# Expert loop of a vision tower: shrinking distances between its steps, an earlier first eviction, and moved small steps

### What is the reference?

```python
logits = einsum('bsh,he->bse', h, Wr) + br
topk_vals, topk_idx = top_k(logits, 2)
router_scores = softmax(topk_vals)
gu = minimum(einsum('bsh,ehf->bsef', h, Wgu) + bgu, 7.0)
gate, up = gu[..., :I], maximum(gu[..., I:], -7.0)
activated = (up + 1.0) * gate * sigmoid(gate * 1.702)
down = einsum('bsei,eih->bseh', activated, Wd) + bd
output = sum(take(down, topk_idx) * router_scores)
h = layernorm(h + output)
```

### What does the change do?

The four tuples at the top are read by `due` as (distance, first step, steps from which the distance is shorter by one each). The route of part two moves by one step on PE, ACT and DVE. `gates(0)` moves ahead of `norm_apply(4)`. A `Silu` of a constant is placed ahead of `shares(0)`, and POOL waits for the gap of the first route ahead of its last split of weights. The deviations of tiles 0 and 1 (a `Sqrt`) and their results move to fixed steps of the loop, `FIRST_PART_DOWN + 3` and `+ 5`, where `FIRST_PART_DOWN` is 17.

```diff
-        SPREAD = (3, 3, (22, 23))
-        HIDDEN = (4, 4, (23, 24))
-        LO = (4, 4, (23, 24))
-        DOWN = (6, 6, ())
+        SPREAD = (3, 3, (14, 16, 18))
+        HIDDEN = (4, 4, (15, 17, 19))
+        LO = (4, 4, (16, 18, 20))
+        DOWN = (6, 6, (18, 20, 22))
...
             for k in range(PAIRS, PIECES):
+                if k == PIECES - 1:
+                    pool.wait_ge(router, 5)
                 split_lo(k)
...
             deviations(4)
+            act.activation(warm[:], eps[:], ACT.Silu).then_inc(warm_done, 1)
             shares(0)
...
-                if u == 12:
+                if u == 13:
                     route_rounded(1)
...
                 for v in due(u, HIDDEN):
-                    if v == UNITS - 2:
-                        act.wait_ge(mv2_done, 2)
-                        act.activation(std[:, 0:2], mv[:, 0:2, 1], ACT.Sqrt, bias=eps[:]).then_inc(std2_done, 1)
                     hidden_hi(v)
+                if u == FIRST_PART_DOWN + 3:
+                    act.wait_ge(mv2_done, 2)
+                    act.activation(std[:, 0:2], mv[:, 0:2, 1], ACT.Sqrt, bias=eps[:]).then_inc(std2_done, 1)
...
-                if u == 9:
+                if u == 10:
                     shares(1)
...
             choose(0, [2])
+            gates(0)
             norm_apply(4)
             choose(0, [3, 4])
             for u in range(LAST_STEP):
-                if u < UNITS:
+                if 0 < u < UNITS:
                     gates(u)
...
-                if u in (8, 9, 10):
-                    choose(1, [(0, 2, 4)[u - 8]])
+                if u in (9, 10, 11):
+                    choose(1, [(0, 2, 4)[u - 9]])
...
-                if u in (8, 9):
-                    choose(1, [(1, 3)[u - 8]])
-                if u == 10:
+                if u in (9, 10):
+                    choose(1, [(1, 3)[u - 9]])
+                if u == 11:
                     share_out(1)
-                if u == 12:
+                if u == 13:
                     route_rests(1)
...
-            results(0, (0, 1))
+                if u == FIRST_PART_DOWN + 5:
+                    results(0, (0, 1))
...
-                if u in (5, 6, 7):
-                    router_logits(1, (u - 3,))
+                if u in (6, 7, 8):
+                    router_logits(1, (u - 4,))
...
-                if u == 11:
+                if u == 12:
                     routes(1)
```

### Where does the old version spend its time?

How to read it: one execution, slowest core, us unless ns; L and a number is a source line. 1 busy time by engine, 2 the same in 40 slices (tenths; PEclk the granted TensorE clock), 3 DMA queues, 4 the chain that set the end, 5 groups by cost and what they waited for, 6 DMA issues and landing times.

```text
span 126.6 us, 2738 instructions
## 1 busy us (share of the span) xinstructions
PE 114.2 (90%) x955; PEld 107.0 (85%) x955; DVE 98.6 (78%) x244; ACT 72.6 (57%) x167; POOL 87.0 (69%) x93
## 2 busy tenths in 40 slices
PE   6888989999899999999799999899999999996740
PEld 2377978998899999899798999899999999995640
DVE  5989988979967388789979969986568484596771
ACT  4395837836666656877863645466546445568110
POOL 8799956992999857957025976575676577799400
PEclk9999999999999999999999999999999999999998
DMA  3999920016155443000000000000000000000012
GB/s 86 363 397 335 375 76 5 0 29 201 12 165 166 120 114 99 20 5 0 0 0 3 5 3 0 0 0 5 0 0 0 3 5 0 3 0 0 0 62 82
DMA packets 4160, 8.66 MB, mean 68 GB/s; under 512 B 443, under 2 KB 1419, under 8 KB 4147
## 3 DMA queue, kind: packets, MB, share of 16 engines
q1 hardware_dynamic: 4146, 8.50, 20.6%
HBM read 8.04 MB, written 0.45 MB: 67 GB/s over the span
## 4 chain that ended last, share of the span: by engine, by line
PE 58%; DVE 20%; issue 7%; ACT 4%; DMA 3%; POOL 3%; POOLq 1%; SPq 1%; DVEq 1%; ACTq 0%
PE bank L1157 22%; PE bank L1203 10%; PE bank L1019 4%; PE bank L1072 4%; PE bank L1056 4%; DMA we_raw<-w_emb 3%; DVE x_lo L636 3%; PE bank L1097 3%; PE bank L1083 2%; PE bank L1180 2%; POOL probs L403 1%; DVE shifted L725 1%; PE bank L1051 1%; DVE hid L873 1%; PE bank L1134 1%
## 5 line engine op out<-in xcount | busy, mean ns | idle before, releaser
L420 POOL TENSOR_TENSOR glu<-silu,spread 128x256 f32<-128x256 f32 (+1 forms) x24 | 21.3, 888 | 18.5 <-ACT spread L599 9.2
L391 POOL TENSOR_TENSOR experts_lo<-stage,experts_hi 128x704 fp32r<-128x704 f32 x12 | 20.1, 1684 | 1.6 <-ACT experts_hi L509 1.6
L429 POOL TENSOR_TENSOR hid_lo<-hid,hid_hi 128x256 fp32r<-128x256 f32 (+1 forms) x22 | 18.7, 852 | 1.7 <-ACT hid_hi L579 1.7
L855 DVE TENSOR_SCALAR gate<-bank,sm 128x256 f32<-128x256 f32 (+1 forms) x24 | 12.6, 523 | 8.7 <-PE bank L1157 8.4
L588 ACT ACTIVATE silu<-gate 128x256 f32<-128x256 f32 (+1 forms) x24 | 10.7, 450 | 14.1 <-DVE gate L855 14.1
L1203 PE MATMUL bank<-experts_hi,hid_hi 128*128 128x192 f32 (+1 forms) x60 | 16.2, 269 | 1.8 <-POOL hid_lo L429 1.8
L579 ACT ACTIVATE hid_hi<-hid 128x256 fp32r<-128x256 f32 (+1 forms) x24 | 10.8, 450 | 10.3 <-DVE hid L873 10.3
L1203 PE MATMUL bank<-experts_hi,hid_lo 128*128 128x192 f32 (+1 forms) x60 | 16.2, 270 | 0.0
L1203 PE MATMUL bank<-experts_lo,hid_hi 128*128 128x192 f32 (+1 forms) x60 | 16.2, 269 | 0.0
L1157 PE MATMUL bank<-h_ahi,experts_hi 128*128 128x256 f32 (+1 forms) x48 | 15.0, 313 | 0.8 <-DVE gate L855 0.8
L873 DVE SCALAR_TENSOR_TENSOR hid<-up,glu 128x256 f32<-128x256 f32 (+1 forms) x24 | 15.0, 635 | 0.0
(11 more groups left out here) (166 smaller groups left out, 345.1 us busy)
## 6 DMA issues: line engine op xcount, KB each, us to landing
stage<-w_experts SPq DMA_DIRECT2D x12, 352.0 KB, 3.2
x_raw<-x_t SPq DMA_DIRECT2D x6, 296.0 KB, 5.2
we_raw<-w_emb SPq DMA_DIRECT2D x1, 480.0 KB, 4.3
wqk_raw<-w_qk SPq DMA_DIRECT2D x1, 384.0 KB, 6.3
out<-result SPq DMA_DIRECT2D x2, 192.0 KB, 2.0
sm<-small SPq DMA_DIRECT2D x1, 271.5 KB, 6.6
sel_raw<-sel SPq DMA_DIRECT2D x1, 240.0 KB
wv_raw<-w_v SPq DMA_DIRECT2D x1, 192.0 KB, 7.1
```

The costliest lines, as they stand in the source:

```text
L391: pool.tensor_tensor(experts_lo[:, lot, cols], stage[:, k % STAGES, :], experts_hi[:, lot, cols].bitcast(F32), ALU.subtract).then_inc(spli ...
L420: pool.tensor_tensor(glu[:, r, 0:n], silu[:, r, 0:n], spread[:, r, 0:n], ALU.mult)\
L429: pool.tensor_tensor(hid_lo[:, r, 0:n], hid[:, r, 0:n], hid_hi[:, r, 0:n].bitcast(F32), ALU.subtract).then_inc(hid_lo_done, 1)
L855: dve.tensor_scalar(gate[:, r, 0:n], bank[GATE_BANK[u % 2]][:, 0:n], sm[:, COL["bg"][0] + t:COL["bg"][0] + t + 1], LIMIT, ALU.add, ALU.min)\
```

### How fast was the old version?

| | before |
|---|---|
| time, median of 3 runs | 128.46 us (128.46 to 128.81) |
| the profiled execution | 128.37 us, of which the span is 126.6 us |
| PE busy in the span | 114.2 us (90%) |
| DVE, POOL, ACT busy | 98.6, 87.0, 72.6 us |
| mean granted TensorE clock | 0.996 of full speed |

### What was expected?

PE was taken to bound the loop, so gains come only where it waits: 1.4 (end) + 0.7 (start) + 0.5 (step 5) + 0.3 (second route) = 2.9 us, giving 125.5 us, range 124.3 to 126.9 us.

### Did it help?

New time over old: 0.986, so faster.

| | before | after |
|---|---|---|
| time, median | 128.46 us | 126.86 us (126.67 to 127.04, 4 runs) |
| ratio to before | | 0.986, 95% interval 0.983 to 0.989 |
| span of the profiled execution | 126.6 us | 125.2 us (time 127.03 us) |
| first gate matmul of the loop | 57.51 us | 57.82 us |
| from there to the end of the span | 69.1 us | 67.4 us |

The kernel became 1.6 us faster.

A forecast was written before the change was run, and what follows sets the result against it.

The forecast's parts named there:

- The end: After the last gate and up: three of seven downs move into the loop, PE's wait for last products shrinks; 1.4 us gain.
- way to the slower side: In the loop: two more Sqrt table loads and POOL's used-up spare time make PE wait, losing 3.5 us; about 129.1 us, slower 0.06.
- 0.4 us of idle time: At the end: PE idle time kept, since the last unit's chain takes about as long as PE's remaining work.
- 1.76 us of idle time: From 111.4 to 118.6 us before the change: PE's idle time while POOL is busy all 7.20 us.
- The start: At the loop's start: PE waits 0.78 us for the first gate eviction; having it earlier gains 0.7 us.
- Step 5: Wait before the second route's logits, 65.67 to 67.38 us, mostly goes; first down then waits for its remainder; 0.5 us net.
- The turned route: Second route, one step later: removes another 0.3 us of waiting, an estimate.

### Why was the prediction right in sign and too large?

The kernel went from 128.46 to 126.86 us, against a forecast of 125.5 us with 124.3 to 126.9 us as the range, so the outcome lies just inside its upper end. The main cause of the gain is what the forecast named: PE bounds the loop, and it waited 1.8 us for the last units' products after the last gate and up matmul. With three of the seven last downs moved into the loop that wait fell to 0.3 us; with the shorter distances and the moved Sqrt and results alone the kernel took 127.47 us, 1.0 us less than before (0.9 us from the first gate matmul on). The second cause, named too, is the start, where PE waited 0.8 us for the first gate eviction: with the new start and the later second route alone the kernel took 127.97 us, 0.5 us less (0.8 us from the first gate matmul on). Point by point:

- **The end, forecast 1.4 us, came out at 0.9 to 1.0 us net, because the loop took back 0.86 us that the sum put at nothing.** The traces of before and after split it. From the first gate matmul of unit 23 to the start of the last statistics it was 11.60 us before and 6.76 us after; three downs of 0.92 us and two spreads of 0.15 us, 3.07 us, were only moved, so the end itself got 1.77 us shorter, more than was forecast. From the first gate matmul of unit 14 to that of unit 23 it was 23.33 us before and 27.26 us after, 3.93 us more where 3.07 us were moved in: 0.86 us came back as waits. The forecast named such waits only in its way to the slower side, not in its sum.
- **Where those 0.86 us lie.** 0.60 us lie in step 16, after a step in which two units at once went through the product with up (from its first up matmul to the next unit's first gate matmul it took 2.32 us, where 1.56 us and one spread of 0.15 us were due). The other 0.26 us lie in step 22 (from its first up matmul to the next unit's first gate matmul 3.04 us; 3.02 us with only the results out of the loop, 2.78 us with the Sqrt out as well) and go with the table loads: a spread's eviction on ACT stood behind the reload for Silu, and PE's next spread behind that eviction.
- **The end was forecast to keep 0.4 us of idle time, since the last unit's own chain would take about as long as the PE work left.** PE's idle time there was 0.32 us, close to that, but not by that chain. The change put the two results of tiles 0 and 1 into step 22, ahead of the last eviction. They took 1.66 us while POOL ran beside them and 0.67 us when it did not, and held the last unit's gate back. With them behind the loop again PE waits nowhere at the end, and the kernel took 125.94 us, 0.9 us less (0.8 us from the first gate matmul on). So these two instructions, which the forecast left out, took back over a third of the 2.5 us that the change brings without them. The end held more than the 1.76 us of idle time from which the forecast started: from the start of the last unit's first gate matmul to that of the last down matmul PE took 11.93 us before, 3.07 us of it for the downs and spreads that were moved, and 6.33 us in the run without a wait there: 2.5 us less for the same work.
- **These results slow down beside POOL.** The Trainium skill's GPSIMD Engine Reference (1. Specifications) says that GpSimd shares its SBUF interfaces with VectorE and that instructions in a two-port mode, or with two SBUF inputs, contend with it. No row shows an instruction's mode, but the times agree: a result (one SBUF tensor) took 781 and 958 ns beside POOL and 373 and 378 ns without it, and the gap at the start (two SBUF inputs) 0.90 us beside POOL's split and 0.14 us ahead of it. No run changed POOL's work alone.
- **The start, forecast 0.7 us, was about right.** With it undone the kernel took 127.50 us, 0.64 us more (0.8 us from the first gate matmul on). Counted from the first gate matmul, PE was 1.01 us ahead of before at step 3; the new wait at the first spread left 0.46 us at step 5.
- **Step 5, forecast 0.5 us, brought nothing.** Before, PE had to wait in step 5 for the input of the second route's logits, and the forecast read that wait off the chain that ended last, from 65.67 to 67.38 us. That was a misreading: PE ran the gate and up of unit 5 in that time, and waited 0.31 us. With the logits one step later this wait went, but the first down waited 0.48 us for its remainder; PE was 0.46 us ahead at step 5 and 0.43 us at step 9. The forecast saw that second wait and still counted a net gain.
- **The turned route, forecast 0.3 us, was right in size:** PE's lead grew from 0.43 us at step 9 to 0.79 us at step 13. With the whole second route a step sooner again, which undoes this and step 5 together (forecast 0.8 us), the kernel took 127.27 us, 0.4 us more (0.2 us from the first gate matmul on), within the overlap of the intervals.
- **The way to the slower side did not come.** It feared that two more table loads in the loop and POOL's filled time would cost 3.5 us. The loads cost the 0.26 us above, and the Sqrt's move pays: with the Sqrt taken out of the loop as well the kernel took 126.87 us, 0.9 us more than with only the results taken out, since its 1.28 us then stand ahead of the last two rounded copies. Moved together, as the change does it, Sqrt and results gained nothing (126.86 us against 126.87 us with neither moved): what the one brings the other takes back. The Trainium skill's ScalarE: Activation LUTs (What ACT_TABLE_LOAD costs) gives about 1283 ns for a load, and about 1380 ns of a drain besides for every switch to another set. All loads in these traces took 1.28 us, but no drain shows: in the run with neither moved the load began at 114.98 us, 0.02 us behind the activation before it, and the Sqrt at 116.27 us, right behind the load.

Sum by the traces from the first gate matmul on: the lead of 0.73 us at step 14 (forecast 1.5 us for start, step 5 and route), less 0.86 us in the rest of the loop (forecast nothing), plus 1.77 us at the end (forecast 1.4 us), is 1.6 us, of 1.7 us measured. That the waits in step 16 come from the shorter distances is shown: PE waits 0.3 us for a spread's eviction there in all six kernels that have them, and in neither of the two that have not. Why it loses 0.60 us there was read from the trace (DVE's two products of the step before took 1.58 us beside POOL, where the same two take 0.41 and 0.50 us in the kernel before) and not tried by a run.

### What carries over to other kernels?

Shortening the distances of a pipeline near its end moves work of the bounding engine from behind the last unit into the loop; price it as the waits at the end, less what the steps in which two units pass at once give back. Work that is moved into freed time must be placed by its engine's order: ahead of the last unit's first eviction, 1.7 us of it lengthened the end by 0.8 us, while behind that unit it took 0.7 us and was free. A table load is best spent where its engine has slack: here that took two more loads than leaving the Sqrt at the end, and still gained 0.9 us. And a gap in the chain that ended last need not be idle time of the engine on either side of it: here 1.7 us of such a gap held 0.3 us of waiting, by PE's own timeline.

### What did the runs show of the hardware?

The last table load ran ahead of the wait of its own activation. ACT in the kernel after (timeline):

```profile
118.12 0.49 ACT L582 ACTIVATE hid_hi<-hid 128x336 fp32r<-128x336 f32 x1 [1.30 <-DVE hid L876]
118.62 1.28 ACT L615 ACT_TABLE_LOAD   x1
121.03 0.30 ACT L615 ACTIVATE std<-mv,eps 128x3 f32<-128x3 f32 x1 [1.12 <-DVE mv L908]
```

The activation waits for the statistics, which DVE ended at about 121.0 us; the load began at 118.62 us, right behind the last copy. So the third Sqrt load that the change needs cost nothing. Tanh needed no load of its own behind Silu's: the two gaps' Tanh and all Silus ran from the load at 58.98 us until the Sqrt in the loop.
